# Linear attention on one core: score matmuls of two heads issued in turn, product by product

### Which function is being tuned?

```python
B, T, D = (2, 256, 128)          # x is given with 8 sequences
H, DK, DV = (16, 64, 64)
def step(carry, qkv):
    S_K, C_QV, G = carry
    q_t, k_t, v_t = qkv
    k_C = jnp.einsum('bhk,bhkv->bhv', k_t, C_QV)
    G = G + k_t[..., :, None] * k_C[..., None, :]
    S_K = S_K + k_t[..., :, None] * k_t[..., None, :]
    C_QV = C_QV + q_t[..., :, None] * v_t[..., None, :]
    S_C = jnp.einsum('bhkj,bhjv->bhkv', S_K, C_QV)
    o_t = jnp.einsum('bhk,bhkv->bhv', q_t, S_C - G)
    return ((S_K, C_QV, G), o_t)
_, outs = jax.lax.scan(step, (S_K0, C_QV0, G0), (q, k, v))
out = outs.transpose(1, 0, 2, 3).reshape(b, t, H * DV)
return out @ W_o
```

### What does the change do?

All waits of a unit now stand ahead of its first score product. Then the three products of the first 256 columns are issued in turn, first head, second head, and so on; the fourth product of each head, over the last 128 columns, follows after all of these. Each head's fourth product still signals its scores as done. Every product has the operands that it had.

```diff
                 def scores(u):
                     h, b = divmod(u, 2)
                     pe.wait_ge(s_qklo, 2 * HP * it + 2 * h + 2)
+                    at = b * T
+                    hi, lo = qkhi[h % 2], qklo[h % 2]
+                    if u:
+                        pe.wait_ge(s_Am, 32 * it + 2 * u)
+
+                    for n, (kk, qq) in enumerate(((hi, hi), (hi, lo), (lo, hi))):
+                        for i in range(2):
+                            d = slice(i * DK, (i + 1) * DK)
+                            pe.matmul(PS[:, 2 + i, 0:T], kk[d, 1, at:at + P], qq[d, 0, at:at + T],
+                                      start=n == 0, stop=n == 2)
                     for i in range(2):
-                        if u:
-                            pe.wait_ge(s_Am, 32 * it + 2 * u - 2 + i + 1)
-                        d, at = slice(i * DK, (i + 1) * DK), b * T
-                        k, q = kT[h % 2][d, :], qT[h % 2][d, :]
-                        hi, lo = qkhi[h % 2][d, :, :], qklo[h % 2][d, :, :]
-                        for n, (kk, qq) in enumerate(((hi, hi), (hi, lo), (lo, hi))):
-                            pe.matmul(PS[:, 2 + i, 0:T], kk[:, 1, at:at + P], qq[:, 0, at:at + T],
-                                      start=n == 0, stop=n == 2)
-                        pe.matmul(PS[:, 2 + i, T:BLK], k[:, at + P:at + T], q[:, at + P:at + T],
+                        d = slice(i * DK, (i + 1) * DK)
+                        pe.matmul(PS[:, 2 + i, T:BLK], kT[h % 2][d, at + P:at + T], qT[h % 2][d, at + P:at + T],
                                   start=True, stop=True).then_inc(s_A, 1)
```

### What did one profiled run look like?

One profiled execution on the slowest core, in us unless ns is written; L12 is line 12 of the kernel. 1 busy time (PEld: TensorE's weight loads), 2 busy tenths in 40 slices (PEclk: granted clock), 3 DMA queues, 4 the chain that ended last, 5 costly groups with the idle time before them and its releaser, 6 DMA issues. The chain is left out here.

```text
span 1635.2 us, 23491 instructions
## 1 busy us (share of the span) xinstructions
PE 1492.9 (91%) x7816; PEld 1099.0 (67%) x7816; DVE 1124.9 (69%) x1761; ACT 856.5 (52%) x1480; POOL 504.3 (31%) x437
## 2 busy tenths in 40 slices
PE   3899959999999968999599999689999997999998
PEld 3667738878787855677386777456666664777776
DVE  5798897566666758988877977743443434678876
ACT  3466634252534334666378888422222223788886
POOL 3287550000000033875415744500000001047454
PEclk9999979999999969999699999867777777899999
DMA  1000010000000000000000000200000000000000
GB/s 56 20 20 20 10 52 2 1 0 0 0 0 0 0 20 20 20 20 11 26 14 15 26 26 14 71 0 1 1 0 0 0 0 27 1 26 27 13 26 26
DMA packets 10387, 25.01 MB, mean 15 GB/s; under 512 B 1456, under 2 KB 4048, under 8 KB 10064
## 3 DMA queue, kind: packets, MB, share of 16 engines
q1 hardware_dynamic: 10320, 24.17, 4.5%
HBM read 23.12 MB, written 1.05 MB: 15 GB/s over the span
## 5 line engine op out<-in xcount | busy, mean ns | idle before, releaser
L244 DVE TENSOR_TENSOR m_hlo<-m_hid,m_hhi 128x512 fp32r<-128x512 f32 x412 | 454.3, 1136 | 94.3 <-ACT m_hhi L530 86.1
L388 PE MATMUL PS<-xhi,m_uphi 128*128 128x512 f32 x560 | 232.9, 416 | 3.6 <-DVE m_hid L674 2.7
L529 ACT ACTIVATE m_hid<-PS,m_raw 128x512 f32<-128x512 f32 x288 | 202.8, 704 | 45.0 <-PE PS L390 42.6
L389 PE MATMUL PS<-xlo,m_uphi 128*128 128x512 f32 x560 | 226.1, 404 | 0.0
L390 PE MATMUL PS<-xhi,m_uplo 128*128 128x512 f32 x560 | 225.4, 403 | 0.0
L341 POOL TENSOR_TENSOR m_acc<-m_acc,m_part 128x512 f32<-128x512 f32 x112 | 152.0, 1358 | 202.4 <-DVE m_part L688 200.0
L63 POOL MEMSET m_eps_ln<- 128x1 f32 x4 | 0.4, 99 | 672.6 <-POOLq L765 343.4
L530 ACT ACTIVATE m_hhi<-PS,m_raw 128x512 fp32r<-128x512 f32 x288 | 204.1, 709 | 0.0
L400 PE MATMUL PS<-m_hhi,m_dnhi 128*128 128x512 f32 x424 | 177.6, 419 | 15.0 <-DVE m_hlo L244 10.7
L401 PE MATMUL PS<-m_hhi,m_dnlo 128*128 128x512 f32 x424 | 168.6, 398 | 0.0
L402 PE MATMUL PS<-m_hlo,m_dnhi 128*128 128x512 f32 x424 | 168.1, 396 | 0.0
(11 more groups left out here) (261 smaller groups left out, 3065.0 us busy)
## 6 DMA issues: line engine op xcount, KB each, us to landing
m_raw<-in_mixB SPq DMA_DIRECT2D x18, 516.0 KB, 3.3
m_raw<-in_mixA SPq DMA_DIRECT2D x18, 388.0 KB, 3.1
a_spread<-in_spread SPq DMA_DIRECT2D x1, 1024.0 KB, 7.9
a_unit<-in_unit SPq DMA_DIRECT2D x1, 1024.0 KB, 8.8
out<-x SPq DMA_DIRECT2D x4, 256.0 KB, 2.4
h_wq<-in_hla_wq SPq DMA_DIRECT2D x1, 512.0 KB, 5.3
h_wk<-in_hla_wk SPq DMA_DIRECT2D x1, 512.0 KB, 6.1
h_wv<-in_hla_wv SPq DMA_DIRECT2D x1, 512.0 KB, 6.9
```

What stands on the lines that cost most here:

```text
L244: engine.tensor_tensor(hlo[k % 2][:, m, :], hid[k % 2][:, m, :], hhi[k % 2][:, m, :].bitcast(F32), ALU.subtract).then_inc(s_lo, 1)
L388: pe.matmul(bank, uphi[i][:, w], g["xhi"][:, group(k)], start=True, stop=False)
L389: pe.matmul(bank, uphi[i][:, w], g["xlo"][:, group(k)], start=False, stop=False)
L529: act.activation(hid[k % 2][:, m, :], src, ACT.Gelu_apprx_tanh, bias=bias)
```

### How long did it take before?

| what | value |
|---|---|
| median of 3 runs | 1635.74 us (1633.27 to 1640.27) |
| the profiled execution, span | 1635.2 us |
| TensorE busy | 1492.9 us, 91% |
| weight loads busy | 1099.0 us, 67% |
| VectorE busy | 1124.9 us, 69% |
| ScalarE busy | 856.5 us, 52% |
| GpSimd busy | 504.3 us, 31% |

### What happened to the run time?

New time over old: 0.9901, so faster.

The kernel takes 1622.19 us, median of 4 runs, where the kernel before takes 1638.01 in the runs beside it: ratio 0.9901, 95% interval 0.9873 to 0.9928, or 15.8 us less with an interval of about 12 to 21. The profiled execution has a span of 1615.6 us.

What follows compares the result with a forecast made beforehand. The prediction took TensorE to bound the linear attention stage. It counted 0.19 us less in each of 64 blocks, 12.2 us in all, with little cost for the joint wait, and so forecast 1623.5 us, range 1615 to 1637.

Steps and rivals of the forecast that it cites:

- TensorE bounds the stage, so what shortens its stream shortens the kernel: Linear attention stage: TensorE busy 78.61 of 80 us from 410 to 490 us, VectorE 54.12, ScalarE 34.63; shortening its stream shortens the kernel.
- The two heads already run side by side, with a lag: Score products: both halves of the array already overlap, the second head 0.23 us behind; a block takes 0.99 us.
- Issued in turn they start nearly together: Score products: second head's last product about 0.22 us earlier; 64 blocks, 14.1 us at most, counted 0.19 us each, 12.2 us.
- The sum as a whole: Whole kernel: the gain of 12.2 us from the lost lag gives 1623.5 us.
- The joint wait costs little: One wait for both heads' masks: little cost, since VectorE waited for score products 31 times, 47.7 us, its masks mostly ahead.
- The rival: Score products: lag comes from the array, masks start later, TensorE waits 0.15 us more a block: 1645 us; slower, chance 0.06.

### Why was the prediction right?

The main cause: before, five matmuls of the first head stood ahead of the second head's first one, and the second head, which works on the other 64 rows of the array, started 0.23 us late in every block of scores (the score products of one unit, both heads). After the change it starts with the first head. The block fell from 0.99 to 0.77 us, 64 blocks give 64 x 0.22 = 14.1 us, and the stage got 14.5 us shorter (334.4 to 319.9) at unchanged load of TensorE (78.61 us of 80). The whole kernel fell from 1638.01 to 1622.19 us, ratio 0.9901 (0.9873 to 0.9928).

- "TensorE bounds the stage, so what shortens its stream shortens the kernel": right. 0.22 us a block in the timeline came out as 14.5 us of the stage, with nothing kept back by another engine. It held in the other direction too: with both heads put on the same 64 rows a block took 1.35 us, 0.58 more than after, and the stage was 36.8 us longer, against 64 x 0.58 = 37.1.
- "The two heads already run side by side, with a lag": right, and it was the reading of the trace on which all hung. On the same 64 rows, one behind the other, a block takes 1.35 us; before the change it took 0.99.
- "Issued in turn they start nearly together": right, and better than counted. I took 0.19 us a block, 12.2 us in all, for blocks held by other things and a start that isn't quite simultaneous. Both starts lie within 0.01 us, and in all 64 blocks the lag is gone; together the blocks gave back 63.8 - 49.4 = 14.4 us. This term was too small by some 2 us (14.5 in the stage); the median's difference of 15.8 us has an interval of 12 to 21 and doesn't tell 12 from 14, the length of the stage does.
- The sum as a whole: 1635.74 less 12.2 gave 1623.5, and 1622.19 was measured. That the two lie 1.3 us apart is in part luck. The kernel before came out at 1638.01 in the runs beside, 2.3 above the value that the sum started from, and the gain was some 2 us more than the sum had.
- "The joint wait costs little": right. With the joint wait alone, head by head, the ratio to before was 1.0004 (0.9985 to 1.0023); with the order in turn and each head's own wait it was 0.9913 (0.989 to 0.9936).
- The rival, that the lag comes from the array (the second head's weight load, or the slow first product) and not from the order, and that the first head, finishing later, makes TensorE wait 0.15 us more a block for masks: false. The first product is still the slow one, 0.22 us to the next against 0.12, but both heads now spend that time at once. So the slow first product gave the lag its length, not its cause. Nor did TensorE wait more: its idle time in the stage is 4.9 us before and after.

The prediction named the order as the cause without saying what in it. The runs showed that it isn't the turn taken product by product that is needed. With the three products head by head and only the fourth products moved to the end the ratio was 0.9896 (0.9846 to 0.9947) and the block 0.78 us: as good. What counts, as far as the runs go, is how many matmuls stand ahead. With three ahead the heads started together, also where two of the three were the two passes of a fourth product and signalled VectorE (block of 0.54 us for the two products). With five ahead, all of one kind, the second head was 0.23 us late again (block of 1.23 us).

### What carries over to other kernels?

Where matmuls of 64 rows come in pairs for the two halves of the array, look at the starts in the timeline, not at busy time (78.61 of 80 us both before and after): when two products on different halves have one start, the second is free; a start that comes a product late is paid once a block. Let at most three matmuls of the first half stand ahead of the second half's first one; alternating is one way, and moving the last products behind both did as well here. Compare the length of the stage that was changed as well as the whole: here the stage told 14.5 us where whole runs spread over 14.

### What did the runs show of the hardware?

- Matmuls on different halves of the rows don't start in the order of issue. In the kernel before, the second head's first product is the sixth matmul of its block, and its start (449.66) stands ahead of the starts of the first head's third product (449.77) and fourth (449.88). The third product in the timeline of TensorE before:

```profile
449.77 0.28 PE L972 MATMUL PS<-h_qkhi,h_qklo 64*128 64x256 f32 x1
```

- The Trainium skill, "TensorE: Matmul & The Clock Gate", section "The mechanism", says that matmuls on different row groups overlap with starts about 4 ns apart, and that matmuls keep program order in start and end. This case's traces agree with the first: over the 64 blocks the second head's first product starts 3 to 4 ns after the first head's with one matmul ahead of it, and 10 ns after with three (starts as the packed traces hold them, in ns). They don't agree with the second as far as starts go; by the row above the measurement decides. Of ends they show nothing, as those are modelled.
- How far ahead of its turn a matmul can start: with three matmuls of the other half ahead it starts with the first of them, with five it doesn't. With five products ahead the late head started 0.01 us after the other's second product (441.11 and 441.10), as if one of the five had first to be out of the way. That one had started, but by its modelled end (440.88 + 0.38 = 441.26) it wasn't done. Counted in this way, by matmuls that have not yet started, the late head passed three, both there and before the change (the third product and the two passes of the fourth), and was held while it had four to pass. By that count four matmuls ahead would do no harm; this is a reading of the starts, and four wasn't tried. Nor was it tried whether the two passes of a fourth product count as one or whether weight loads, one to each matmul here, count.
- A signal to another engine on a matmul, or a wait between two, did not keep them from starting together (block of 0.54 us with the signal between, 0.77 us with the wait).
